# Window attention stage: three queue orders in the step of a group, on VectorE, GpSimd and TensorE

## Chip, cores and metric

One core of a Trainium2 chip runs the whole program. The metric is the device time of one execution in microseconds (us), as the median of several runs.

## The reference

The input is four images of 128 channels and 112 x 112 pixels. The program computes two residual blocks, one behind the other.

```
x = x + window_attention(group_norm(x))
x = x + linear_attention_block(group_norm(x))
```

The diff touches the first one. `group_norm` takes mean and variance over 4 channels and all pixels of an image, so an image's statistics must be complete before its first window is normalised. `window_attention` cuts the image into windows of 8 x 8 pixels, applies a layer norm over the 128 channels of each pixel, projects to q, k and v, and computes, for each of 8 heads of 16 channels,

```
scores = q k^T / 4
out = softmax(scores) v
```

Then it projects the heads' outputs with `w_out` and adds the result to the pixels. The second block (a linear attention, a 3 x 3 depthwise convolution, a feed-forward layer of 1024 channels) is the dense stage that follows the attention stage.

## The kernel before

An image stays in on-chip memory as `ximg`, 128 channels on the partitions and 112 x 112 pixels along them. It is cut into 14 strips of 8 rows. A strip has 14 windows, which are worked on as two groups: the even group (`gg` = 0) has four pairs of windows, 512 pixels, and the odd group (`gg` = 1) has three pairs, 384 pixels. Over four images there are 112 groups, numbered G.

The program is written by hand per engine: every engine has its own queue of instructions, and semaphores order the engines among themselves. All five engines walk the groups with `group_loop`. For each image the strips 1 to 11 are a hardware loop, and the strips 0, 12 and 13 are written out. In the loop the order in which an engine does the work of a step is exactly the order of the calls in its `step` function. The work is spread over several steps: in step G an engine works on groups G - 2 to G + 3.

The pieces that matter, with their lines:

- `gn_apply` (ScalarE, L634) writes normalised pixels `xg`; `ln_transpose` (TensorE, L1271) brings the pixels of a group to the partitions, into bank 5.
- `ln_stats` and `ln_moments` (VectorE, L932 and L940) give the mean and variance `lnmv` per pixel. `ln_rstd` (GpSimd, L517 and L519) adds an epsilon and takes the power -1/2: `lnve`, `lnrs`. `ln_norm` (VectorE, L947) writes the centred and scaled rows `xc`.
- `ln_back` (TensorE, L1277) transposes `xc` back; `xn_evac` (ScalarE, L642 and L644) writes `xn` and its high part, `xn_low` (GpSimd, L525) the low part.
- `project_q` and `project_k` are three matmuls each (L1282 to L1284) into banks 7 and 4, `project_v` (L1301) into bank 7. `q_evac` and `k_evac` (ScalarE, L650, L657, L659) and `v_evac` (VectorE, L958, tile `vx`) take them out. `cast_q` and `cast_k` (GpSimd, L540 and L533) make bfloat16 copies.
- `score_rows` (TensorE, L1319) multiplies the bfloat16 copies to find the row maxima, which `maxima` (VectorE, L965, tile `mx`) takes. It writes the four banks that `exps` of the group before reads, so it waits for `prob`.
- `score_cols` (L1334 and L1339) computes the scores transposed, with the maxima subtracted; `exps` (ScalarE, L666) writes `prob`; `attend` (L1350) multiplies by `vx`; `normalise` (VectorE, L977 and L981) divides by the sums and writes `oh`.
- `out_transpose` (TensorE, L1359) transposes `oh` into bank 4, `ot_evac` (ScalarE, L674) takes it out as `ot`, `out_project` (L1365) multiplies by the output weights into bank 4, `ob_evac` (ScalarE, L679) writes `ob`, and `residual` (GpSimd, L553) adds it to `ximg`.
- `strip_stats` (VectorE, L827, reading `ximg`) takes the statistics of a finished strip for the second block's norm, in odd steps.
- `next_stats` (VectorE, L827, reading `xs`) takes those of a strip of the next image for its first norm: two instructions over 448 pixels each. In the loop it runs once per strip, in the even step. Image 3 has none. SyncE loads `xs` (L409), one strip at a time, as soon as the strip before is summed; behind each load its queue holds the store and the reload of a finished strip (L417, L425), which wait for `strip_stats`.

Bank 4 is written in turn by `project_k`, `out_transpose` and `out_project`, so `out_transpose` must come behind `k_evac`. In the kernel before, it stands behind `score_rows`, whose wait for the cast of k covers that.

In step G of the even group the order was: on VectorE `maxima(G)`, half of `normalise(G - 1)`, `ln_stats(G + 2)`, the copy of the transposed maxima, `ln_moments(G + 2)`, the other half of `normalise(G - 1)`, `ln_norm(G + 2)`, `v_evac(G + 1)`, `next_stats`; on GpSimd `xn_low(G + 1)`, `residual(G - 2)`, `ln_rstd(G + 2)`, `cast_q(G + 1)`, `cast_k(G + 1)`.

Of the kernel before, what the change touches and what calls it, by code (L numbers as in the profile page):

```python
# [31 lines left out]
NIMG, C, H, W = 4, 128, 112, 112  # L32
# [18 lines left out]
GN_STRIP = 12  # L51
# [26 lines left out]
def build(nc, x_d, vec_d, fc1b_d, dw_d, wm_d, cm_d, w1_d, w2_d, sel_d, out_d):  # L78
    with ExitStack() as ctx:
# [3 lines left out]
        def sem(name):  # L83
            return ctx.enter_context(nc.semaphore(name))
# [151 lines left out]
        k_ready = sem("k_ready")  # L236
# [95 lines left out]
        def strip_back(i, s):  # L332
            return (i - 1, STRIPS - 1) if isinstance(s, int) and s == 0 else (i, s - 1)

        def norms_at(i):


            return ((0, i + 1),) * (i + 1 < NIMG) + ((1, i - 1),) * (i > 0)

        def at_norms(i, s):  # L340
            return isinstance(s, int) and s == GN_STRIP
# [40 lines left out]
        def hold(eng):  # L382

            eng.sem_inc(waits_passed, 1)
# [103 lines left out]
        def _(pool):  # L488
# [24 lines left out]
            def ln_rstd(G, gg):  # L513
                n = GROUP_PAIRS[gg]
                pool.wait_ge(lnmv_ready, G + 1)
                hold(pool)
                g.tensor_scalar_add(lnve[:, gg, 0:n], lnmv[:, gg, 0:n, 1], LN_EPS).then_inc(lnve_ready, 1)  # L517
                pool.wait_ge(lnve_ready, G + 1)
                g.tensor_tensor(lnrs[:, gg, 0:n], lnve[:, gg, 0:n], neghalf[:, 0:n], ALU.pow)\  # L519
                    .then_inc(lnrs_ready, 1)  # L520

            def xn_low(G, gg):
                n = P * GROUP_PAIRS[gg]
                pool.wait_ge(xn_ready, G + 1)
                g.tensor_tensor(xns[1][:, gg, 0:n], xn[:, gg, 0:n], xns[0][:, gg, 0:n].bitcast(F32),  # L525
                                ALU.subtract).then_inc(xnl_ready, 1)

            def cast_k(G, gg):

                n = GROUP_PAIRS[gg]  # L530
                pool.wait_ge(k_ready, G + 1)
                hold(pool)
                g.tensor_copy(k16[:, gg, 0:2 * n], kx[:, gg, 0:2 * n]).then_inc(k16_ready, 1)  # L533

            def cast_q(G, gg):

                n = GROUP_PAIRS[gg]
                pool.wait_ge(q_ready, G + 1)
                hold(pool)
                g.tensor_copy(q16[:, gg, 0:2 * n], qs[:, gg, 0:2 * n]).then_inc(q16_ready, 1)  # L540
# [8 lines left out]
            def residual(G, s, gg):  # L549
                pool.wait_ge(ob_ready, G + 1)  # L550
                hold(pool)
                xw = windows(s, gg)
                g.tensor_tensor(xw, xw, by_window(ob[:, gg, :], gg), ALU.add).then_inc(x1_ready, 1)  # L553

            def step(G, i, s, gg, near):
                ng = 1 - gg
                if near(1):
                    xn_low(G + 1, ng)
                if near(-2):
                    residual(G - 2, strip_back(i, s)[1], gg)  # L560
                if near(2):
                    ln_rstd(G + 2, gg)
                if near(1):
                    cast_q(G + 1, ng)
                    cast_k(G + 1, ng)
                if at_norms(i, s) and gg == 0:
                    gn_coef(i + 1, norms_at(i))
# [252 lines left out]
        def _(dve):  # L820
# [185 lines left out]
            def next_stats(i, n):  # L1006

                dve.wait_ge(xs_loaded, (i * STRIPS + n + 1) * 16)
                hold(dve)
                bn_halves(lambda h: gst1[:, bass.ds(n * 2 + h, 1), :].rearrange("p a c -> p (a c)"), xs)\  # L1010
                    .then_inc(xs_done, 1)

            def strip_stats(i, s, done):

                dve.wait_ge(x1_ready, done)
                hold(dve)
                bn_halves(lambda h: gst2[:, i % 2, bass.ds(s * 2 + h, 1), :].rearrange("p a c -> p (a c)"),
                          ximg[:, bass.ds(s * STRIP, STRIP)]).then_inc(x1_summed, 1)
# [10 lines left out]
            def step(G, i, s, gg, near):  # L1029
                ng = 1 - gg  # L1030
                norms = at_norms(i, s) and gg == 0
                if norms and i == 0:
                    late_scale()
                if norms:
                    norm_moments(norms_at(i))
                maxima(G, gg)
                if near(-1):
                    normalise(G - 1, ng, 1)
                if near(2):
                    ln_stats(G + 2, gg)  # L1040
                if norms:
                    norm_spread(i + 1, norms_at(i), 6)
                mt_evac(G, gg)
                if norms:
                    norm_variance(i + 1, norms_at(i), 6)
                if i + 1 < NIMG and isinstance(s, int) and s == 0:
                    next_stats(i, gg)
                if near(2):
                    ln_moments(G + 2, gg)
                if near(-1):  # L1050
                    normalise(G - 1, ng, 0)
                if gg == 1 and near(-2):
                    strip_stats(*strip_back(i, s), G - 1)
                if near(2):
                    ln_norm(G + 2, gg)
                if near(1):
                    v_evac(G + 1, ng)
                if i + 1 < NIMG:
                    if gg == 0 and not (isinstance(s, int) and (s == 0 or s >= GN_STRIP)):
                        next_stats(i, s + 2)  # L1060
                    if gg == 1 and isinstance(s, int) and s == 0:
                        next_stats(i, 2)
                if gg == 1 and i == 0 and isinstance(s, int) and s == STRIPS - 1:
                    late_low()
                if gg == 1 and i > 0 and isinstance(s, int) and s == STRIPS - 1:
                    dve.wait_ge(gcoef_ready, i + 2)
                    fold_norm(i - 1)
# [177 lines left out]
        def _(pe):  # L1245
# [63 lines left out]
            def score_rows(G, gg, reuse):  # L1309


                pe.wait_ge(q16_ready, G + 1)
                pe.wait_ge(k16_ready, G + 1)
                if reuse:
                    pe.wait_ge(prob_ready, G)
                for w in range(2 * GROUP_PAIRS[gg]):
                    t, w2 = w // 2, w % 2
                    for j in range(QUADS):
                        m = mm(bank[j][64 * w2:64 * w2 + 64, P * t:P * t + P], q16[quad_rows(j), gg, w, :],  # L1319
                               k16[quad_rows(j), gg, w, :, :].rearrange("p s k -> p (s k)"), start=True, stop=True)  # L1320
                m.then_inc(smax_mm, 1)
# [33 lines left out]
            def out_transpose(G, gg):  # L1355
                pe.wait_ge(oh_ready[0], G + 1)
                pe.wait_ge(oh_ready[1], G + 1)
                for t in range(GROUP_PAIRS[gg]):
                    m = tr(bank[4][:, P * t:P * t + P], oh[:, gg, P * t:P * t + P], cmat("ident"))  # L1359
                m.then_inc(ot_mm, 1)  # L1360
# [18 lines left out]
            def step(G, i, s, gg, near):  # L1379
                ng = 1 - gg  # L1380
                norms = at_norms(i, s) and gg == 0
                score_rows(G, gg, near(-1))
                if near(-2):
                    out_transpose(G - 2, gg)
                pe.wait_ge(v_ready, G + 1)
                if near(-1):
                    attend(G - 1, ng, 1)
                if near(2):
                    pe.wait_ge(xn_ready, G + 2)
                    ln_transpose(G + 2, gg)  # L1390
                if near(-2):
                    out_project(G - 2, gg)
                if near(-1):
                    attend(G - 1, ng, 0)
                if norms:
                    group_means(i + 1, norms_at(i), 6)
                    group_variances(i + 1, norms_at(i), 6)
                transpose_maxima(G, gg)
                if near(1):
                    pe.wait_ge(xnl_ready, G + 2)  # L1400
                    if near(-1):
                        pe.wait_ge(oh_ready[1], G)
                    project_q(G + 1, ng)
                    if near(-2):
                        pe.wait_ge(ob_ready, G - 1)
                    project_k(G + 1, ng)
                score_cols(G, gg)
                if near(1):
                    pe.wait_ge(q_ready, G + 2)
                    project_v(G + 1, ng)  # L1410
                if near(2):
                    ln_back(G + 2, gg)
# [242 lines left out]
```

## Time and profile before

| | |
|---|---|
| median of 3 runs | 2625.9 us (2620.97 to 2631.47) |
| the profiled execution | 2624.75 us |
| its span | 2623.0 us |
| TensorE matmul busy | 2475.6 us (94%) |
| VectorE busy | 2101.6 us (80%) |
| ScalarE busy | 2138.7 us (82%) |
| GpSimd busy | 1715.5 us (65%) |
| loads of `xs`, issue to landing | 3.3 us, median |

Times inside the profile are counted from the start of its span. A row of the timeline gives the start, the duration of a run of equal instructions, the engine (PE is TensorE, DVE is VectorE, ACT is ScalarE, POOL is GpSimd, SPq is SyncE's queue), the line, the operation with its tiles, the count, and in brackets how long the engine was idle before it and whose work released it. The attention stage ends at about 1085 us; the dense stage follows.

### The profile page before, as it was taken

How to read it: one execution, taken by the hardware profiler on the slowest of the kernel's cores; microseconds unless marked ns; L12 is line 12 of the kernel's file. 1: busy time of each engine (PE TensorE's matmuls, PEld its weight loads, DVE VectorE, ACT ScalarE, POOL GpSimd, SP SyncE). 2: the span in 40 equal slices, each digit the busy share in tenths (PEclk: the TensorE clock that was granted, in tenths of full speed). 3: DMA queues.
4: the chain of work that ended last, by engine and by line, in shares of the span. 5: the costliest groups of instructions: out<-in, count | busy, mean ns of one | idle time of the engine just before them, and what ended most of it. 6: DMA issues, size and time to landing. Idle time of an engine off the chain costs nothing.

```text
span 2623.0 us, 111004 instructions
## 1 busy us (share of the span) xinstructions
PE 2475.6 (94%) x45772; PEld 2095.5 (80%) x45772; DVE 2101.6 (80%) x4316; ACT 2138.7 (82%) x3757; POOL 1715.5 (65%) x1714
## 2 busy tenths in 40 slices
PE   3999799989998999899899999999999999999999
PEld 2677567766776777798788989889898898988988
DVE  6888688878887888667778888888888888888885
ACT  2777577767776777566599999999999999999998
POOL 2555455545555555566477777777777777777778
PEclk9999899999999999999999999999999999999999
DMA  4222122212221111244301011110111111100000
GB/s 153 72 84 77 45 91 72 80 57 93 77 70 53 51 56 56 88 138 122 91 29 42 31 42 43 39 42 32 42 43 39 42 35 39 43 25 21 21 18 25
DMA packets 55799, 152.27 MB, mean 58 GB/s; under 512 B 6608, under 2 KB 20944, under 8 KB 55632
## 3 DMA queue, kind: packets, MB, share of 16 engines
q1 hardware_dynamic: 55632, 149.93, 17.5%
q8 instruction: 119, 1.95, 0.3%
q14 instruction: 48, 0.39, 0.0%
HBM read 98.52 MB, written 51.38 MB: 57 GB/s over the span
## 4 chain that ended last, share of the span: by engine, by line
PE 80%; DVE 10%; ACT 3%; issue 3%; POOL 3%; DVEq 0%; DMA 0%; SPq 0%; POOLq 0%; ACTq 0%
PE bank L1282 10%; PE bank L1284 9%; PE bank L1283 9%; PE quad_banks L1282 8%; PE quad_banks L1284 8%; PE quad_banks L1283 8%; PE quad_banks L1339 4%; PE quad_banks L1440 3%; PE bank L1507 3%; DVE mx L965 3%; PE bank L1440 3%; PE bank L1350 2%; PE bank L1365 2%; PE bank L1301 2%; DVE gst L827 2%
## 5 line engine op out<-in xcount | busy, mean ns | idle before, releaser
L606 POOL TENSOR_TENSOR hl<-hf,hh 128x448 fp32r<-128x448 f32 x896 | 1025.2, 1155 | 308.0 <-ACT hf L788 301.9
L787 ACT ACTIVATE hh<-quad_banks,fc1i 128x448 fp32r<-128x448 f32 x896 | 583.8, 652 | 67.6 <-PE quad_banks L1284 61.9
L1165 DVE SCALAR_TENSOR_TENSOR bank<-oring,dw,bank 128x448 f32<-128x448 f32 x896 | 615.1, 687 | 20.0
L788 ACT ACTIVATE hf<-quad_banks,fc1i 128x448 f32<-128x448 f32 x896 | 585.0, 653 | 0.0
L1282 PE MATMUL quad_banks<-t1h,w_hi 128*128 128x448 f32 x896 | 365.7, 408 | 5.6 <-DVE t1l L1184 5.6
L1282 PE MATMUL bank<-hh,w_hi 128*128 128x448 f32 x896 | 328.2, 366 | 0.0
L1284 PE MATMUL bank<-hl,w_hi 128*128 128x448 f32 x896 | 327.9, 366 | 0.0
L1284 PE MATMUL quad_banks<-t1l,w_hi 128*128 128x448 f32 x896 | 327.7, 366 | 0.0
L1283 PE MATMUL bank<-hh,w_lo 128*128 128x448 f32 x896 | 327.3, 365 | 0.0
L1283 PE MATMUL quad_banks<-t1h,w_lo 128*128 128x448 f32 x896 | 326.8, 365 | 0.0
L525 POOL TENSOR_TENSOR xn_lo<-xn,xn_hi 128x512 fp32r<-128x512 f32 x112 | 128.9, 1151 | 246.8 <-ACT xn_hi L644 246.8
L553 POOL TENSOR_TENSOR ximg<-ximg,ob 128x512 f32 (+1 forms) x112 | 127.9, 1142 | 168.8 <-ACT ob L679 168.8
L965 DVE TENSOR_REDUCE mx<-quad_banks 128x32 bf16<-128x2048 f32 x112 | 226.8, 2025 | 12.6 <-PE quad_banks L1319 9.6
L666 ACT ACTIVATE prob<-quad_banks 128x2048 f32<-128x2048 f32 x112 | 186.4, 1664 | 52.0 <-PE quad_banks L1339 51.3
L1350 PEld LDWEIGHTS bank<-vx,prob 128*32 128x32 f32 x12544 | 131.9, 110 | 102.0 <-issue 91.0
L1282 PEld LDWEIGHTS quad_banks<-t1h,w_hi 128*128 128x128 f32 x896 | 168.8, 188 | 39.0 <-issue 26.5
L1283 PEld LDWEIGHTS quad_banks<-t1h,w_lo 128*128 128x128 f32 x896 | 168.8, 188 | 32.3 <-issue 20.4
L958 DVE COPY vx<-bank 64x512 f32<-64x512 f32 x224 | 139.0, 621 | 64.6 <-PE bank L1301 63.0
L1170 DVE TENSOR_TENSOR dwl<-bank,dwh 128x448 fp32r<-128x448 f32 x112 | 70.0, 625 | 144.5 <-ACT dwh L774 144.5
L947 DVE TENSOR_SCALAR xc<-bank,lnmv,lnrs 128x128 f32<-128x128 f32 x392 | 134.5, 403 | 60.9 <-POOL lnrs L519 60.9
L1284 PEld LDWEIGHTS bank<-hl,w_hi 128*128 128x128 f32 x896 | 168.3, 188 | 14.3
L1284 PEld LDWEIGHTS quad_banks<-t1l,w_hi 128*128 128x128 f32 x896 | 168.6, 188 | 13.4
(186 smaller groups left out, 5864.7 us busy)
## 6 DMA issues: line engine op xcount, KB each, us to landing
ximg<-x SPq DMA_DIRECT2D x112, 448.0 KB, 3.4
ximg<-x_in SPq DMA_DIRECT2D x56, 448.0 KB, 3.4
x<-ximg SPq DMA_DIRECT2D x56, 448.0 KB, 2.5
y_out<-yb SPq DMA_DIRECT2D x112, 224.0 KB, 1.9
xs<-x_in SPq DMA_DIRECT2D x42, 448.0 KB, 3.3
wm<-wm_in SPq DMA_DIRECT2D x1, 512.0 KB, 5.2
w1f<-w_in SPq DMA_DIRECT2D x1, 512.0 KB, 8.6
w<-w_in SPq DMA_DIRECT2D x1, 512.0 KB, 9.6
```

Of the source, the lines that this page charges most:

```text
L606: g.tensor_tensor(hl[:, k, :], hf[:, k, :], hh[:, k, :].bitcast(F32), ALU.subtract).then_inc(hl_ready, 1)
L666: a.activation(prob[:, :, 0:n // 64].rearrange("p j w q -> p j (w q)"), quad_banks[:, :, 0:n], ACT.Exp)\
L787: a.activation(hh[:, j, :], p, ACT.Gelu, bias=bias)
L788: a.activation(hf[:, j, :], p, ACT.Gelu, bias=bias).then_inc(hf_ready, 1)
L958: m = d.tensor_copy(vx[64 * e:64 * e + 64, gg, 0:2 * n, :, (HD + 1) * e:(HD + 1) * e + HD], src)
L965: d.tensor_reduce(dst, quad_banks[:, :, 0:P * n].rearrange("p j (e k) -> p j e k", k=64), AX.X, ALU.max)\
L1165: m = d.scalar_tensor_tensor(acc, src, dw[:, k:k + 1], acc, ALU.mult, ALU.add)
L1282: mm(out, w[0], x[0], start=start, stop=False)
L1283: mm(out, w[1], x[0], start=False, stop=False)
L1284: return mm(out, w[0], x[1], start=False, stop=stop)
L1350: m = mm(bank[6 + h][32 * q:32 * q + 32, c:c + VCOLS], prob[:, j, w, 32 * (q % 2):32 * (q % 2) + 32], vx[:, gg, w, j, :], start=True, stop ...
L1440: m = mm(bank[2 + cc][:, 2 * P * t:2 * P * t + 2 * P], x[:, sp, c], w.rearrange("p a b -> p (a b)"), start=(k == 0), stop=(k == 2))
```

## The change

Three calls change their places in the `step` functions.

- VectorE: in even steps of the loop, `next_stats` goes from behind `v_evac` to ahead of `ln_norm`. In strip 0 nothing changes.
- GpSimd: in even steps, `ln_rstd(G + 2)` goes ahead of `residual(G - 2)`. In odd steps it stays behind.
- TensorE: in odd steps, `out_transpose(G - 2)` goes ahead of `score_rows(G)`, with a wait on `k_ready` of its own. In even steps it stays behind.

```diff
@@ -556,9 +556,11 @@
                 ng = 1 - gg
                 if near(1):
                     xn_low(G + 1, ng)
+                if gg == 0 and near(2):
+                    ln_rstd(G + 2, gg)
                 if near(-2):
                     residual(G - 2, strip_back(i, s)[1], gg)
-                if near(2):
+                if gg == 1 and near(2):
                     ln_rstd(G + 2, gg)
                 if near(1):
                     cast_q(G + 1, ng)
@@ -1051,15 +1053,14 @@
                     normalise(G - 1, ng, 0)
                 if gg == 1 and near(-2):
                     strip_stats(*strip_back(i, s), G - 1)
+                if i + 1 < NIMG and gg == 0 and not (isinstance(s, int) and (s == 0 or s >= GN_STRIP)):
+                    next_stats(i, s + 2)
                 if near(2):
                     ln_norm(G + 2, gg)
                 if near(1):
                     v_evac(G + 1, ng)
-                if i + 1 < NIMG:
-                    if gg == 0 and not (isinstance(s, int) and (s == 0 or s >= GN_STRIP)):
-                        next_stats(i, s + 2)
-                    if gg == 1 and isinstance(s, int) and s == 0:
-                        next_stats(i, 2)
+                if i + 1 < NIMG and gg == 1 and isinstance(s, int) and s == 0:
+                    next_stats(i, 2)
                 if gg == 1 and i == 0 and isinstance(s, int) and s == STRIPS - 1:
                     late_low()
                 if gg == 1 and i > 0 and isinstance(s, int) and s == STRIPS - 1:
@@ -1379,9 +1380,14 @@
             def step(G, i, s, gg, near):
                 ng = 1 - gg
                 norms = at_norms(i, s) and gg == 0
-                score_rows(G, gg, near(-1))
+                if gg == 0:
+                    score_rows(G, gg, near(-1))
                 if near(-2):
+                    if gg == 1:
+                        pe.wait_ge(k_ready, G + 1)
                     out_transpose(G - 2, gg)
+                if gg == 1:
+                    score_rows(G, gg, near(-1))
                 pe.wait_ge(v_ready, G + 1)
                 if near(-1):
                     attend(G - 1, ng, 1)
```

## Rows read from the trace of the kernel before

**Rows 1.** Windows: start:end, length, busy us (instructions) per engine, PEclk, DMA share, GB/s

```profile
356.16:513.27 157.11, 149.57 (x5645) 113.51 (x5643) 139.21 (x369) 120.80 (x163) 87.86 (x108) 1.00 0.24 79
...
873.54:1027.12 153.58, 147.91 (x5643) 112.84 (x5643) 129.51 (x351) 120.77 (x163) 87.64 (x108) 1.00 0.16 54
```

**Rows 2.** Timeline (start, us, instruction, idle before <- releaser), image 1, VectorE and GpSimd

```profile
410.63 0.69 ACT L679 ACTIVATE ob<-bank,vec 128x512 f32<-128x512 f32 x1 [1.22 <-PE bank L1365]
...
411.61 1.28 POOL L553 TENSOR_TENSOR ximg<-ximg,ob 128x512 f32 x1 [1.69 <-ACT ob L679]
...
412.24 0.38 DVE L940 BATCH_NORM_AGGREGATE lnmv<-lnst 128x2 f32<-128x6 f32 x4
...
412.80 0.42 DVE L981 TENSOR_TENSOR oh<-bank,rden 128x256 f32<-128x256 f32 x1
...
412.85 0.23 POOL L517 TENSOR_SCALAR lnve<-lnmv 128x4 f32<-128x4 f32 x1
...
413.17 1.03 POOL L519 TENSOR_TENSOR lnrs<-lnve,neghalf 128x4 f32<-128x4 f32 x1
...
414.16 0.50 POOL L540 CAST q<-qs 128x384 bf16<-128x384 f32 x1
...
414.23 1.37 DVE L947 TENSOR_SCALAR xc<-bank,lnmv,lnrs 128x128 f32<-128x128 f32 x4 [1.01 <-POOL lnrs L519]
...
414.61 0.83 POOL L533 CAST k<-kx 128x768 bf16<-128x768 f32 x1
...
415.52 1.12 DVE L958 COPY vx<-bank 64x384 f32<-64x384 f32 x2
...
416.66 1.15 DVE L827 BATCH_NORM_STATS2 gst<-xs 128x448 f32 x2
...
417.85 1.76 DVE L965 TENSOR_REDUCE mx<-quad_banks 128x24 bf16<-128x1536 f32 x1
```

**Rows 3.** Timeline, the same strip: TensorE and ScalarE

```profile
414.62 1.88 ACT L666 ACTIVATE prob<-quad_banks 128x2048 f32<-128x2048 f32 x1 [0.62 <-PE quad_banks L1339]
...
415.66 0.66 PE L1277 MATMUL bank<-cm,xc 128*128 128x128 f32 x4 [0.23 <-DVE xc L947]
...
416.64 0.37 PE L1319 MATMUL quad_banks<-k,q 32*64 32x128 bf16 x24 [0.33 <-ACT prob L666]
...
416.94 0.55 PE L1359 MATMUL bank<-cm,oh 128*128 128x128 f32 x3
...
417.71 0.59 ACT L674 ACTIVATE ot<-bank,vec 128x384 f32<-128x384 f32 x1
...
420.38 0.47 PE L1282 MATMUL bank<-xn_hi,pw_hi 128*128 128x512 f32 x1 [0.20 <-DVE oh L981]
```

**Rows 4.** Timeline, the same place in a strip of image 3

```profile
964.91 1.88 ACT L666 ACTIVATE prob<-quad_banks 128x2048 f32<-128x2048 f32 x1 [0.62 <-PE quad_banks L1339]
...
966.94 0.37 PE L1319 MATMUL quad_banks<-k,q 32*64 32x128 bf16 x24 [0.33 <-ACT prob L666]
...
967.40 1.76 DVE L965 TENSOR_REDUCE mx<-quad_banks 128x24 bf16<-128x1536 f32 x1 [0.47 <-PE quad_banks L1319]
...
968.80 0.81 PE L1365 MATMUL bank<-ot,wm 128*128 128x384 f32 x2
...
970.28 0.48 PE L1282 MATMUL bank<-xn_hi,pw_hi 128*128 128x512 f32 x1
```

**Rows 5.** Timeline, the odd half before: strip statistics beside the power

```profile
404.04 0.42 DVE L981 TENSOR_TENSOR oh<-bank,rden 128x256 f32<-128x256 f32 x1
...
404.38 0.88 POOL L519 TENSOR_TENSOR lnrs<-lnve,neghalf 128x3 f32<-128x3 f32 x1
...
404.39 1.15 DVE L827 BATCH_NORM_STATS2 gst<-ximg  x2
...
405.46 1.04 DVE L947 TENSOR_SCALAR xc<-bank,lnmv,lnrs 128x128 f32<-128x128 f32 x3
```

**Rows 6.** Timeline of SyncE, strip 0 of image 1

```profile
331.94 5.64 SPq L409 DMA_DIRECT2D xs<-x_in  x2
```

## The prediction

> **What bounds the kernel now.** I read the table of engines first, then the busy slices: TensorE is busy 94% of the span, but in the attention stage (to about 1085 us) TensorE, VectorE and ScalarE all show gaps, so no engine's sum is the answer there. The second half of the span, the dense stage, is not touched by the diff. Then I took two stretches by windows, each of nine whole strips from the maxima of one even step (`gg` = 0) to those of another: images 0 to 2, which also gather the next image's statistics, need 157.11 / 9 = 17.46 us a strip; image 3, which has no next image, needs 153.58 / 9 = 17.06 us, with the same matmuls and a granted clock of 1.00, the 2.4 GHz level, in both [rows 1]. The difference, 0.39 us a strip, is the mark for the first part of the change: the statistics alone are 1.15 us of VectorE [rows 2], so two thirds of them are hidden already.
>
> Last I followed the chain of waits through one strip in order of time. In the even step it runs: output evacuation `ob` (ends 411.32), residual sum on GpSimd (411.61), variance root (412.85 and 413.17), centred rows `xc` (414.23, after 1.01 us of idle VectorE), `vx` (415.52), statistics of the next image (416.66), maxima (417.85) [rows 2]; then TensorE starts the next projection at 420.38, released by VectorE's `oh` [rows 3]. In image 3 the same projection is released by TensorE's own queue, and the maxima wait 0.47 us for the score rows, which wait 0.33 us for `prob` [rows 4]. I measure from the start of `prob`: projection after 420.38 - 414.62 = 5.76 us in images 0 to 2, after 970.28 - 964.91 = 5.37 in image 3. The rest of the strip is the same in both, 17.46 - 5.76 = 11.70 and 17.06 - 5.37 = 11.69, so this stretch is where the change is worth something.
>
> **Part by part.**
> *Variance root ahead of the residual (even step).* Nothing is added, two instructions pass one. The moments end at 412.24 + 0.38 = 412.62; the root starts at 412.85, 0.23 later [rows 2]. A wake-up of GpSimd after a wait costs about that anyway (`ob` end to residual: 411.61 - 411.32 = 0.29), so between 0 and 0.2 us is won by itself; I take 0. What it does is take the residual off this path. What is queued behind: the residual, then both casts. The residual occupies GpSimd from 411.61 to 412.85, 1.24 us by spacing. New order: powers from 413.17; next instruction 0.99 later (414.16); residual to 415.40; cast of q, 0.45, to 415.85; cast of k, 0.83, ends 416.68 instead of 415.44 [rows 2]. Nobody waits for the residual before the strip statistics, half a strip later. The score rows wait for the casts: 416.68 + 0.14 (as `prob` end 416.50 to score rows 416.64 [rows 3]) = 416.82, against 416.64 now.
>
> *Statistics ahead of `xc` and `vx` (even step).* They fill the 1.01 us in which VectorE waits for the powers. The odd half shows this very order: `oh` to statistics 0.35, statistics to `xc` 1.07 [rows 5]. Put behind `oh` at 412.80 this gives `xc` at 412.80 + 0.35 + 1.07 = 414.22, while the powers release it at 414.23 [rows 2]. So `xc` and `vx` keep their times and VectorE is free at 415.52 + 1.12 = 416.64, not 417.82. If the cover were gone it would cost the 1.15 back. The added hazard is that `xc` and `vx` now queue behind the wait for the load of `xs`. That load is issued when the statistics before end, in the loop nearly a strip ahead; only in strip 1 is it near: the second load of [rows 6] is through its issue at 331.94 + 5.64 = 337.58, lands 3.3 us later by the page's median, about 341, and strip 1 asks for it not long after. Cost 0 to 1 us in each of three strips; I take 0. On SyncE the next load leaves 416.66 - 413.15 = 3.5 us sooner; its queue then waits for the strip sum as before.
>
> *Output transposition ahead of the score rows (odd step).* Nothing is added but a wait on k's evacuation; the cast of k, which needs the same, starts at 414.61 [rows 2], so that wait is always past, and `oh` of two groups back is older still. The three transpositions (0.55 us with the last one's tail; what follows may start a little sooner, so 0.48 as my estimate, between 0.3 and 0.55 [rows 3]) move into the hole in which TensorE waits for `prob`. The transposition of `xc` starts at 415.66 and takes 0.62 of 0.66 before the next can start: 416.28. Output transposition to 416.76; score rows at 416.82 by the casts. They start 0.18 later than now, but the work behind them starts at about 417.2 in place of 416.94 + 0.48 = 417.4.
>
> *The sum.* Maxima: score rows + 0.46 (967.40 - 966.94 [rows 4]) = 417.28, VectorE being free; they are at 417.85 now, so 0.57 sooner. VectorE then allows the projection 420.38 - 417.85 = 2.53 later [rows 2, 3]: 419.81, or 5.19 after `prob`. TensorE's own queue allows it at image 3's 5.37 or sooner by what the transpositions save. What is late next is ScalarE: the output projection of image 3 starts 968.80 - 964.91 = 3.89 after `prob`, and it can't start before `ot`, which ends at 417.71 + 0.59 = 418.30, plus 0.14, so 3.82 [rows 3, 4]. By starts that leaves 0.07; as the transpositions ahead of it still stream past its start, up to 0.2; at least 0. I take 0.10, near the row's 0.07. Projection: 5.27, against 5.76 and 5.37. Each image has 11 strips in the loop. Images 0 to 2: 33 x (0.39 + 0.10) = 16.2 us; image 3: 11 x 0.10 = 1.1. The twelve unrolled strips keep their order of statistics and have stalls of their own; 0, with 0 to 0.3 each as bounds. Together 17.3 us. The profiled execution took 2624.75 us: 2607.4. The median of the runs is 1.15 above that execution, so 2608.6.
>
> **The rivals.**
> *B, the casts take it back.* The sum uses spacings on GpSimd. By durations instead, with the 0.29 of set-up that the residual shows after a wait: 414.20 + 0.29 + 1.28 + 0.50 + 0.83 = 417.10, score rows at 417.24, maxima 417.70, projection 420.23 [rows 2 to 4]. That leaves 0.15 x 33 = 5 us, and in image 3 the score rows come 2.62 after `prob`, so the projection 2.62 + 0.46 + 2.53 = 5.61, 0.24 later than now: -2.6. Net 2.4 us: 2623.5, no measurable change. For it: the residual's address hangs on the strip register. Against it: behind the powers GpSimd took the cast after 0.99, inside their 1.03 [rows 2], so set-up seems to pass beside the work. The Trainium skill (Perfetto Trace Analysis, GPSIMD Engine Instruction) calls GpSimd spans unreliable and times them from start to start; by that rule the sum stands, by the durations this rival does.
>
> *C, slower: the powers can't run beside the statistics.* The statistics now sit on VectorE exactly while GpSimd takes the powers. Did one hold the other up for its whole length, the powers would start at about 414.25, 1.1 us late, and with them `xc`, the residual, the casts: score rows 417.92, `xn` and `ot` 1.1 later, output projection at 418.44 + 1.1 = 419.54, the main projection 970.28 - 968.80 = 1.48 behind it at 421.02, 0.64 later than now: 33 x 0.64 = 21 us, median 2647. It decides from about 0.4 us of lateness on, as 5.27 + 0.4 nears 5.76. Against it: in the other half statistics (404.39, 1.15 us) and powers (404.38, 0.88 us) already run side by side, and the statistics take 1.15 there as they do alone [rows 2, 5]. The Trainium skill (SBUF — State Buffer, SBUF: two separate sides) says that VectorE and GpSimd share a port pair which an instruction can hold exclusively, VectorE only in its two-port modes or with two inputs in SBUF; by that rule this would happen if the statistics were such an instruction, and the rows of the other half say that they are not.
>
> *D, the change doesn't do what it says.* Were the statistics still ahead of the maxima because `xs` is late in every strip, VectorE would stand as long as it does now and nothing changes: 2626. Against it: `xs` is asked for 3.5 us sooner, but its load also leaves 3.5 us sooner.
>
> **How the numbers follow.** A, the forecast, 0.66, its gain 13 to 25 us: 12.9 is image 3's rate for 33 strips, 25 adds 0.2 instead of 0.1 in 44 strips and 0.3 in twelve. B 0.22 and D 0.02. C 0.07. 0.03 for what I don't see. The measurement of this kernel tells about 0.5%, 13 us, from no change, and that is A's lower end: the runs shown lie between 2620.97 and 2631.47, so a true gain of 13 to 15 may read as none. Of A I give 0.61 to faster and 0.05 to same; B and D add 0.24 and the rest 0.02 to same, C and the last 0.01 to slower. Range: from A's best, 2601, down 1 for the median's scatter, to B's 2623.5 less the little that its tail holds: 2600 to 2622.
>
> **What would show it.** Right: strips of images 0 to 2 at about 16.97 us and of image 3 at 16.96; `xc` still released by the powers with almost no idle VectorE ahead of it; `xs` statistics between `oh` and `xc`; the score rows of the odd step released by the cast of k or by TensorE's queue; the projection no longer released by `oh`. Wrong: an idle of TensorE ahead of the score rows that names GpSimd's cast and is over 0.3 us (B), powers that start late or last longer than 1.03 us beside the statistics (C), image 3 slower than 17.06, or a strip 1 that waits for `xs`.

## The result, and the profile after

The changed kernel takes 2607.84 us (median of 9 runs, 2604.74 to 2609.93), beside 2620.65 for the kernel before (9 runs, 2616.00 to 2631.47). The ratio is 0.9948, with a 95% interval of 0.9937 to 0.9959: 0.5% faster, about 13 us, where 17.3 us were forecast. The median of before from nine runs lies 5 us under that of the three runs that the forecast started from, so that the forecast time, 2608.6, came out closer than the forecast gain, by luck.

The profiled execution took 2604.95 us with a span of 2603.2. The windows of the same nine strips as in [rows 1], image 1 first and image 3 below:

```profile
347.11:500.38 153.27, 148.27 (x5645) 113.28 (x5643) 138.56 (x369) 120.86 (x163) 87.47 (x108) 1.00 0.25 81
853.98:1007.29 153.31, 148.30 (x5643) 113.25 (x5643) 129.75 (x352) 120.85 (x163) 87.45 (x108) 1.00 0.16 54
```

Images 0 to 2 now run at 153.27 / 9 = 17.03 us a strip, 0.43 less than before, and image 3 at 153.31 / 9 = 17.03, 0.03 less. VectorE is busy 8.8 us longer in the upper window, which holds the statistics of the next image, and the windows last equally long: these statistics cost nothing any more.

The even step of one strip of image 1, on GpSimd and VectorE, as the timeline of the changed kernel has it. It answers to [rows 2]:

```profile
402.43 0.23 POOL L517 TENSOR_SCALAR lnve<-lnmv 128x4 f32<-128x4 f32 x1 [2.89 <-DVE lnmv L942]
...
402.74 1.03 POOL L519 TENSOR_TENSOR lnrs<-lnve,neghalf 128x4 f32<-128x4 f32 x1
...
402.76 1.15 DVE L829 BATCH_NORM_STATS2 gst<-xs 128x448 f32 x2
...
403.74 1.27 POOL L553 TENSOR_TENSOR ximg<-ximg,ob 128x512 f32 x1
...
403.83 1.35 DVE L949 TENSOR_SCALAR xc<-bank,lnmv,lnrs 128x128 f32<-128x128 f32 x4
...
405.41 0.83 POOL L533 CAST k<-kx 128x768 bf16<-128x768 f32 x1
...
406.81 1.76 DVE L967 TENSOR_REDUCE mx<-quad_banks 128x24 bf16<-128x1536 f32 x1 [0.58 <-PE quad_banks L1320]
```

The new order is there: root, residual, casts on GpSimd; statistics, then `xc` on VectorE. GpSimd now waits 2.89 us for the moments instead of 1.69 for `ob`. The statistics start at 402.76, the powers at 402.74; `xc` follows both at 403.83 and shows no idle time ahead of it, where [rows 2] had 1.01 us. The maxima are now 0.58 us late by the score rows, not by VectorE's own queue.

TensorE and ScalarE in the same strip, which answers to [rows 3] and [rows 4]:

```profile
404.24 1.88 ACT L668 ACTIVATE prob<-quad_banks 128x2048 f32<-128x2048 f32 x1 [0.62 <-PE quad_banks L1340]
...
405.73 0.49 PE L1360 MATMUL bank<-cm,oh 128*128 128x128 f32 x3
...
406.34 0.37 PE L1320 MATMUL quad_banks<-k,q 32*64 32x128 bf16 x24
...
406.68 0.77 ACT L646 ACTIVATE xn_hi<-bank,vec 128x512 fp32r<-128x512 f32 x1
...
407.34 0.58 ACT L676 ACTIVATE ot<-bank,vec 128x384 f32<-128x384 f32 x1
...
407.58 0.54 PE L1272 MATMUL bank<-cm,xg 128*128 128x128 f32 x3 [0.17 <-ACT xn_hi L646]
...
407.98 0.30 PEld L1366 LDWEIGHTS bank<-ot,wm 128*128 128x128 f32 x2
407.98 0.91 PE L1366 MATMUL bank<-ot,wm 128*128 128x384 f32 x2
...
408.82 0.77 PE L1351 MATMUL bank<-vx,prob 128*32 128x34 f32 x64
...
409.56 0.48 PE L1283 MATMUL bank<-xn_hi,pw_hi 128*128 128x512 f32 x1
```

The output transposition (405.73) runs ahead of the score rows (406.34), and no wait stands at either. But a new wait has come two places later: the transposition of `xg` (407.58) is released by ScalarE's high part of `xn`, which ends at 406.68 + 0.77 = 407.45. From `prob` to the projection it is 409.56 - 404.24 = 5.32 us, against 5.76 before in images 0 to 2 and 5.37 in image 3.

Outside the loop nothing can be read off one pair of traces. The eleven written-out strips between maxima (strips 0, 12 and 13 of each image) take 236.2 us in the trace of before and 232.9 in that of after, and between 230.4 and 239.2 in the traces of all the runs below. The first strip of the loop scatters as well over these traces, from 17.9 to 22.5 us. The other ten repeat: nine run at the rate of the windows, and the last, which is longer, moves with them (20.55 us before and 20.09 after in image 0).

### The profile page after: what moved, and what is told of

The parts are those of the page before. It is cut to its first block, busy times and chain, and to the rows that moved or that the text cites. A ratio compares the mean times of both kernels' runs of the same rounds, so it can differ in the third digit from the quotient of the medians.

```text
span 2603.2 us, 111004 instructions
## 1 busy us (share of the span) xinstructions
PE 2462.8 (95%) x45772; PEld 2088.9 (80%) x45772; DVE 2099.2 (81%) x4316; ACT 2139.0 (82%) x3757; POOL 1713.3 (66%) x1714
## 4 chain that ended last, share of the span: by engine, by line
PE 84%; DVE 6%; issue 4%; ACT 4%; DMA 1%; POOL 0%; SPq 0%; DVEq 0%; POOLq 0%; ACTq 0%
PE bank L1283 10%; PE bank L1285 10%; PE bank L1284 10%; PE quad_banks L1283 8%; PE quad_banks L1285 8%; PE quad_banks L1284 8%; PE quad_banks L1340 6%; PE bank L1351 3%; PE bank L1513 3%; PE quad_banks L1446 3%; PE bank L1366 3%; PE bank L1446 3%; PE bank L1302 2%; PE bank L1272 2%; DVE mx L967 1%
## 5 line engine op out<-in xcount | busy, mean ns | idle before, releaser
L1284 PEld LDWEIGHTS bank<-hh,w_lo 128*128 128x128 f32 x896 | 168.3, 188 | 12.9
L1283 PEld LDWEIGHTS bank<-hh,w_hi 128*128 128x128 f32 x896 | 168.3, 188 | 12.8 <-POOL hl L608 0.4
```

The source lines that it names most:

```text
L1283: mm(out, w[0], x[0], start=start, stop=False)
L1284: mm(out, w[1], x[0], start=False, stop=False)
```

## The experiments

Theory 1: the place of the statistics carries the gain, and the other two parts are worth little by themselves. Its rival: the three parts only work together, because the residual would hold the root and with it `xc` back as soon as VectorE gets early. The first four runs shared a chip, and so did the next four and the last three. The diffs are cut to the calls that move, without their conditions. In each fence the row of image 1 stands first, that of image 3 second, nine strips each, in the columns of [rows 1]; a single row is image 1's.

### The statistics alone

```diff
 # VectorE, even step
+    next_stats(i, s + 2)
     ln_norm(G + 2, gg)
     v_evac(G + 1, ng)
-    next_stats(i, s + 2)
```

> Only the statistics move. Theory 1 (their place alone carries the gain; the root is as early with the residual ahead of it, since the moments end only 0.2 us before it): strips of images 0 to 2 fall from 17.46 to 17.07, image 3's rate of before; image 3 stays at 17.06; the maxima of the odd half wait for the score rows, which wait for prob. Total gain some 12 us. Rival (the residual ahead of the root holds xc back as soon as VectorE gets early, so that the parts only work together): images 0 to 2 stay at 17.3 or more.

```profile
352.98:506.57 153.59, 147.92 (x5645) 112.87 (x5643) 138.70 (x369) 120.81 (x163) 87.61 (x108) 1.00 0.25 81
855.20:1008.78 153.58, 147.91 (x5643) 112.87 (x5643) 129.49 (x351) 120.76 (x163) 87.63 (x108) 1.00 0.16 54
```

17.07 and 17.06, as theory 1 had it; ratio to before 0.9952 (0.9937 to 0.9967). The timeline shows why the root's place doesn't matter:

```profile
408.50 0.23 POOL L517 TENSOR_SCALAR lnve<-lnmv 128x4 f32<-128x4 f32 x1
...
408.80 1.15 DVE L827 BATCH_NORM_STATS2 gst<-xs 128x448 f32 x2
...
408.82 1.03 POOL L519 TENSOR_TENSOR lnrs<-lnve,neghalf 128x4 f32<-128x4 f32 x1
...
409.88 1.37 DVE L947 TENSOR_SCALAR xc<-bank,lnmv,lnrs 128x128 f32<-128x128 f32 x4
...
412.29 0.37 PE L1318 MATMUL quad_banks<-k,q 32*64 32x128 bf16 x24 [0.33 <-ACT prob L666]
```

The root still comes behind the residual, at 408.50 and 408.82, and the statistics stand beside the powers at 408.80. `xc` starts at 409.88 without idle time. The score rows are released by `prob`, as in [rows 4].

### The output transposition alone

```diff
 # TensorE, odd step
+    pe.wait_ge(k_ready, G + 1)
+    out_transpose(G - 2, gg)
     score_rows(G, gg, near(-1))
-    out_transpose(G - 2, gg)
```

> Only the output transposition moves. Theory 1: images 0 to 2 stay at 17.46, because VectorE, late by the statistics, releases the projection through oh; image 3 falls to 17.03, the changed kernel's rate, because ScalarE's high part of xn releases the next transposition. Rival (the transposition carries part of the gain by itself): images 0 to 2 at 17.40 or less.

```profile
354.72:511.76 157.04, 149.79 (x5645) 113.89 (x5643) 139.15 (x370) 120.81 (x163) 87.89 (x108) 1.00 0.25 79
866.76:1020.05 153.29, 148.25 (x5643) 113.29 (x5643) 129.51 (x352) 120.79 (x163) 87.60 (x108) 1.00 0.16 54
```

17.45 in image 1, as before, and 17.03 in image 3, where no statistics are in the way. One run took 2617.6 us.

### The root alone

```diff
 # GpSimd, even step
+    ln_rstd(G + 2, gg)
     residual(G - 2, strip_back(i, s)[1], gg)
-    ln_rstd(G + 2, gg)
     cast_q(G + 1, ng)
```

> Only the variance root moves. Theory 1: nothing won, as the root starts at most 0.03 us sooner; the residual now delays the casts by 1.2 us and so the score rows of the odd half by some 0.15: image 3 rises from 17.06 to 17.2; images 0 to 2 stay at 17.46, since VectorE's maxima come later than the score rows anyway. Rival (the root is what was late): images 0 to 2 at 17.2 or less.

```profile
352.14:509.05 156.91, 149.74 (x5645) 113.61 (x5643) 139.38 (x369) 120.79 (x163) 87.50 (x108) 1.00 0.25 79
867.63:1021.93 154.30, 147.94 (x5643) 112.93 (x5643) 129.68 (x351) 120.69 (x163) 87.31 (x108) 1.00 0.16 54
```

17.43 in image 1, 0.02 less than before: the root starts 0.20 us behind the end of the moments and not 0.23. Image 3 rises from 17.06 to 17.14, half of what was expected. The score rows of image 3 show where it comes from:

```profile
944.37 0.37 PE L1321 MATMUL quad_banks<-k,q 32*64 32x128 bf16 x24 [0.45 <-POOL k L533]
```

They now wait 0.45 us for the cast of k, in place of 0.33 for `prob` [rows 4]. One run took 2621.22 us.

### Statistics and transposition, without the root

The diffs of the first two runs together.

> Statistics and transposition move, the root stays behind the residual. Theory 1: all strips of the loop at 17.03, as with all three parts; the score rows are released by prob or by TensorE's own queue instead of coming 0.1 us later with the cast of k; total as the changed kernel, gain 13 us. Rival (the root's place is needed): images 0 to 2 at 17.2 or more, gain under 8 us.

```profile
351.69:504.95 153.26, 148.16 (x5645) 113.22 (x5643) 138.73 (x369) 120.86 (x163) 87.60 (x108) 1.00 0.25 81
```

17.03, and the same in image 3, as with all three parts. Five runs give 0.9943 (0.9930 to 0.9957), which can't be told from the changed kernel's 0.9948. The root's move adds nothing, and theory 1 stands.

### Statistics and root, without the transposition

> Statistics and root move, the output transposition stays behind the score rows. If the root's move costs what it cost alone in image 3 (0.08 us a strip, through the casts and the score rows), all loop strips are at 17.14, in images 0 to 2 as in image 3. If it costs nothing once the statistics are out of the way, they are at 17.06.

```profile
351.86:506.19 154.33, 147.94 (x5645) 112.92 (x5643) 138.42 (x370) 120.76 (x163) 87.33 (x108) 1.00 0.25 80
```

17.15, and the same in image 3: the root's move costs 0.08 us a strip when the score rows stand first in TensorE's queue. The score rows of image 1 here, and the transposition of `xg` in the run before this one, which has the early output transposition and no move of the root:

```profile
411.48 0.37 PE L1320 MATMUL quad_banks<-k,q 32*64 32x128 bf16 x24 [0.44 <-POOL k L533]
...
412.17 0.54 PE L1270 MATMUL bank<-cm,xg 128*128 128x128 f32 x3 [0.25 <-ACT xn_hi L644]
```

The score rows come 2.11 us after `prob` here and just as late, 2.10, in the changed kernel. What hides the cost there is the next wait: with the output transposition out of the way, TensorE waits for the high part of `xn`, 0.25 us without the root's move and 0.17 with it, and the transposition of `xg` starts 3.34 us after `prob` in both. One run took 2616.11 us.

### All of the second attend half early

Theory 2 asks what bounds the changed kernel: ScalarE's chain from `prob` over `xn` and its high part to `ot`. If so, work that needs none of these must fit into TensorE's hole for nothing.

```diff
 # TensorE, odd step, on the changed kernel
     attend(G - 1, ng, 1)
+    attend(G - 1, ng, 0)
     ln_transpose(G + 2, gg)
     out_project(G - 2, gg)
-    attend(G - 1, ng, 0)
```

> The changed kernel, and in odd steps all of the second attend half goes ahead of the transposition of xg and the output projection. Theory 2 (ScalarE's chain prob, xn, high part, ot is what bounds the changed kernel: TensorE idles ahead of the transposition for the high part, and the output projection waits for ot): the hole is filled, the next projection starts some 0.2 us sooner, but ob is ready 0.3 us later and with it residual, strip statistics and xc, whose slack of about 0.3 is then used up; strips at 16.85 to 17.0. Rival (VectorE's oh or the casts bound it, ScalarE's chain has slack): 17.03 or more.

Here the row of image 1 alone; image 3 is at the same rate.

```profile
349.74:500.92 151.18, 146.02 (x5645) 112.65 (x5643) 138.30 (x370) 119.66 (x163) 87.00 (x108) 1.00 0.26 82
```

16.80, 0.05 under the range that was expected: the slack of `ob` was not used up. From the waits of the same stretch (who waited for whom; total, times, longest):

```profile
PE bank L1283 <- DVE oh L983: 1.6, 9, 0.2
```

The projection now waits for VectorE's `oh` in each of the nine strips. The same answer names GpSimd's low part of `xn` at the load of its weights, but in the strip after 406 us that is done at 410.77, `oh` at 411.14, and the projection starts at 411.29. One run took 2611.12 us.

### Half of it early

`attend` gets bounds on its pairs. In odd steps the first pair of the second half goes ahead, and the second pair stays where it was.

```diff
 # TensorE, odd step, on the changed kernel
     attend(G - 1, ng, 1)
+    attend(G - 1, ng, 0, 0, 1)
     ln_transpose(G + 2, gg)
     out_project(G - 2, gg)
-    attend(G - 1, ng, 0)
+    attend(G - 1, ng, 0, 1, 2)
```

> The changed kernel, and in odd steps the first pair of the second attend half (32 of 64 matmuls) goes ahead of the transposition of xg. Theory 2: the hole is filled while ob keeps its time; strips at 16.83 to 16.88, 44 of them, 7 to 9 us less than the changed kernel, ratio to before about 0.992. Rival (ScalarE's chain has slack): 17.03, no gain on the changed kernel.

```profile
349.37:500.53 151.16, 147.72 (x5644) 113.58 (x5643) 138.35 (x370) 120.86 (x163) 87.45 (x108) 1.00 0.26 82
854.65:1005.86 151.21, 147.65 (x5643) 113.57 (x5643) 129.52 (x352) 120.85 (x163) 87.46 (x108) 1.00 0.16 54
```

16.80 in both, 0.03 under the range that was expected, and the same rate as with the whole half early. Ratio to before 0.9915 (0.9897 to 0.9932). TensorE and ScalarE in the odd step:

```profile
408.24 1.03 PE L1351 MATMUL bank<-vx,prob 128*32 128x34 f32 x96
...
408.29 0.78 ACT L646 ACTIVATE xn_hi<-bank,vec 128x512 fp32r<-128x512 f32 x1
...
409.21 0.55 PE L1272 MATMUL bank<-cm,xg 128*128 128x128 f32 x3
...
410.36 0.42 DVE L983 TENSOR_TENSOR oh<-bank,rden 128x256 f32<-128x256 f32 x1
...
410.93 0.47 PE L1283 MATMUL bank<-xn_hi,pw_hi 128*128 128x512 f32 x1
```

The 96 matmuls of `attend` last past the end of the high part (408.29 + 0.78 = 409.07), and the transposition at 409.21 waits for nobody. The hole is filled with 32 matmuls that had been in the queue behind it, and each strip is 0.23 us shorter. The output projection starts 3.74 us after `prob`, as in the changed kernel, with more work ahead of it and less behind it. Theory 2 stands: ScalarE's chain was the bound. The next one shows too: `oh` ends at 410.78 and the projection starts 0.15 later, as it does in the run before, where `oh` releases it.

### The same without the root

> As the run before, with the root back behind the residual. Theory 2, with the root's move worth nothing: 16.78 to 16.88, as fast or 0.05 faster, because the score rows no longer come 0.08 later with the cast of k. Rival (with the hole filled, the root's earlier place begins to pay): slower than the run before by 0.05 or more.

```profile
350.03:500.64 150.61, 147.88 (x5644) 113.02 (x5643) 138.47 (x369) 120.79 (x163) 87.43 (x108) 1.00 0.26 82
849.22:999.84 150.62, 147.86 (x5643) 113.03 (x5643) 129.39 (x351) 120.82 (x163) 87.41 (x108) 1.00 0.16 55
```

16.73 and 16.74, 0.06 less than with the root ahead, a little under the range again; ratio to before 0.9904 (0.9884 to 0.9924). The same place of a strip, first with the root ahead (the run before):

```profile
405.85 1.88 ACT L668 ACTIVATE prob<-quad_banks 128x2048 f32<-128x2048 f32 x1 [0.62 <-PE quad_banks L1340]
...
407.01 0.83 POOL L533 CAST k<-kx 128x768 bf16<-128x768 f32 x1
...
407.94 0.37 PE L1320 MATMUL quad_banks<-k,q 32*64 32x128 bf16 x24
```

and then with the root behind the residual (this run):

```profile
406.27 0.83 POOL L533 CAST k<-kx 128x768 bf16<-128x768 f32 x1
...
406.31 1.88 ACT L666 ACTIVATE prob<-quad_banks 128x2048 f32<-128x2048 f32 x1 [0.62 <-PE quad_banks L1338]
...
408.34 0.37 PE L1318 MATMUL quad_banks<-k,q 32*64 32x128 bf16 x24
...
410.76 0.42 DVE L981 TENSOR_TENSOR oh<-bank,rden 128x256 f32<-128x256 f32 x1
...
411.33 0.47 PE L1281 MATMUL bank<-xn_hi,pw_hi 128*128 128x512 f32 x1
```

With the root ahead the cast of k ends at 407.01 + 0.83 = 407.84, the score rows start 0.10 later, 2.09 after `prob`. Without, the cast is through at 407.10, and the score rows come 2.03 after `prob`. These 0.06 us go on through the maxima and `oh`, which ends 4.93 and 4.87 us after `prob`, to the projection, 5.08 and 5.02 after it, and they are the whole difference of the rates: once the hole is filled, the late casts are no longer hidden, and the root's move costs a little.

### The best version beside the changed kernel

> The changed kernel once more, as the partner of the next run on the same chip. Ratio to before 0.994 to 0.996, loop strips 17.03.

> Statistics, output transposition and half attend early, root behind the residual, timed beside the changed kernel. If the strips of the loop carry the difference, 44 x (17.03 - 16.74) = 13 us less than the run before: ratio to before 0.989 to 0.991. If the written-out strips give it back, no difference to the run before.

The changed kernel: 2606.55 us, ratio 0.9945 (0.9929 to 0.9960). The version with statistics, transposition and half attend, root behind the residual: 2599.37 us, ratio 0.9914 (0.9897 to 0.9931). Its strips of image 1:

```profile
350.41:501.02 150.61, 147.89 (x5644) 112.95 (x5643) 138.56 (x369) 120.80 (x163) 87.64 (x108) 1.00 0.26 82
```

16.73 again, so the ten strips of each image that repeat give 40 x 0.29 = 11.6 us, and the medians differ by 7.2, between the two cases that were expected. In the two profiled executions the eleven written-out strips and the four first strips of the loop took 316.2 us in this version and 308.2 in the changed kernel. They took 311.8 in the earlier run of this same version, so part of it belongs to the execution and not to the kernel. A strip of that kind, strip 0 of image 1, first in the changed kernel's run and then in this version's:

```profile
308.24:329.21 20.97, 16.31 (x557) 12.52 (x557) 17.55 (x45) 12.30 (x16) 9.50 (x12) 0.92 0.18 51
306.47:330.27 23.80, 18.74 (x557) 15.07 (x557) 17.47 (x46) 12.30 (x16) 8.04 (x11) 0.71 0.14 42
```

The granted clock, 1.00 (the 2.4 GHz level) in the strips that repeat, was 0.92 and 0.71 on average here, and the same 557 matmuls were busy for 16.31 and 18.74 us. Over all the runs, longer times of such a strip tend to go with a lower clock; which of the two comes first is not shown. A cost of the half attend is not excluded either: its four runs with the early transposition took 311.8 to 321.8 us in these fifteen strips, the others 306.7 to 313.8. No run of this version (2596.88 to 2602.05 us) was as slow as the fastest of the changed kernel beside it (2605.09), so it beats both kernels.

### Half attend without the early transposition

> Statistics and half attend early, but the output transposition again behind the score rows. Theory 2: TensorE then waits for prob ahead of the score rows and finds no hole later, so the half attend fills nothing: 17.06, as with the statistics alone; the early transposition is what turns one wait into another that the half attend can fill. Rival (the half attend helps by itself): 16.9 or less.

```profile
352.83:506.24 153.41, 147.75 (x5644) 112.63 (x5643) 138.55 (x369) 120.73 (x163) 87.41 (x108) 1.00 0.25 81
```

17.05, and the same in image 3, 0.02 under the statistics alone. The half attend is worth 0.30 us a strip with the early transposition and next to nothing without it: TensorE then waits for `prob` ahead of the score rows, and a wait can only be filled by work that stands ahead of it in the queue. One run took 2610.97 us.

## Why the prediction was right, and where it was off

**What bounds the kernel, and the statistics.** This was right. The comparison of image 3 with images 0 to 2 gave 0.39 us a strip, and the statistics alone brought images 0 to 2 to image 3's rate. The reasoning from the odd half, that statistics between `oh` and `xc` end when the powers end, held: 1.07 us from their start to `xc`, in both places.

**The root.** Taken at 0 of 0 to 0.2. Alone it was worth 0.02 us a strip in images 0 to 2. The cost that the step named, casts 1.24 us later, came to 0.08 a strip in image 3. In the changed kernel it is hidden, as the sum had it, though behind a wait that the sum did not have, that for the high part of `xn`: the score rows came 2.10 us after `prob` and not the 2.20 forecast.

**The term that was mis-sized.** It is the 0.10 us by which TensorE's own queue was to pass image 3's rate in all 44 strips of the loop. It measured 0.04 in images 0 to 2 and 0.03 in image 3. That ScalarE is late next was right. What was off is the room that its chain leaves: 0.07 by starts, 0.10 as taken, 0.05 as measured. The step looked at the output projection's wait for `ot` only; `ln_transpose` stands ahead of that projection and waits for the high part of `xn`, one place earlier in ScalarE's order. In the trace of before, image 3:

```profile
968.70 0.30 PEld L1365 LDWEIGHTS bank<-ot,wm 128*128 128x128 f32 x2
...
969.54 0.77 PE L1350 MATMUL bank<-vx,prob 128*32 128x34 f32 x64
```

The projection does start 3.74 us after `prob` and not 3.89; it then lasts 0.91 us, not 0.81, and the `attend` behind it starts 4.58 after `prob`, which is only 0.05 sooner than image 3's 969.54 - 964.91 = 4.63. By the load of its weights (PEld) the projection is 0.05 sooner too, 3.74 against 968.70 - 964.91 = 3.79. The estimate took the earlier start of one row for an earlier end. Which of the two waits holds the projection is not separated: the load stands 0.06 us behind the end of `ot` and 0.40 behind the start of the transposition of `xg`. The two half-attend runs show that ScalarE's chain holds it: it starts 3.74 after `prob` in them as well, and 0.23 us a strip came free once work from behind it stood ahead of it.

**The sum.** The sum counted eleven strips of an image, but the first one of the loop does not hold the rate. With ten strips the forecast would have been 30 x 0.49 + 10 x 0.10 = 15.7 us in place of 17.3, and with the term as measured it is 30 x 0.43 + 10 x 0.03 = 13.2. The medians differ by 12.8, and the ratio's interval, 0.41 to 0.63% of 2620.65, is 10.7 to 16.5 us. What the other strips add is inside that: they scatter by more than the rest of the sum.

**The rivals.** B, the casts take it back, was wrong: GpSimd went from the powers to the residual in 1.00 us (402.74 to 403.74), so its set-up passes beside the work, and spacings were the right measure. The Trainium skill (Perfetto Trace Analysis, GPSIMD Engine Instruction) times GpSimd so, and this trace agrees with it. The sign of B, a wait of over 0.3 us for the cast, shows only where the transposition stays late (0.45 us with the root alone, 0.44 with statistics and root), and it costs 0.08 us a strip there. C, the powers held up by the statistics, was wrong: they take 1.03 us beside the statistics and the statistics 1.15, as before. By the rule on the shared port pair (the Trainium skill, SBUF — State Buffer, SBUF: two separate sides) this is what two instructions look like of which neither keeps the other out. D was wrong: in the loop `xs` made nobody wait, in strip 1 either. The one wait for it in the trace is 1.02 us in strip 0 of image 0, where the order is the old one.

**The chances.** Faster had 0.61, with a gain of 13 to 25 us. The measured 12.8 us lie at the lower end of that, where images 0 to 2 reach image 3's rate and little more is won. That the time came out 0.8 us from the forecast one is luck: the forecast gain was 4.5 us too large and the starting point 5 us too high.

## What to carry to other kernels

When an image, a layer or a head of the same kernel lacks the work that you mean to hide, its rate tells what hiding that work can win: here 0.39 of the 0.43 us a strip. Filling a wait helps until the next wait behind it in the same queue: go on down the queue past the first one that you find, and look for work that depends on neither. Here the wait for `prob` gave way to one on ScalarE's chain, and that one to `oh`. Parts of one change should be run apart: here one part carried it, one was worth 0.03 us a strip until a later reorder used it, and one cost 0.06 to 0.08 wherever no other wait hid it.

## What was not expected of the hardware

The start of a TensorE row is not a promise of its end: the output projection started 0.15 us sooner after `prob` than in image 3 before, and what stood behind it only 0.05. I had read the starts as the measure. In the trace of before the load of the weights starts 0.10 us ahead of the matmul (968.70 and 968.80); in the changed kernel both start at 407.98, and the matmul's row is 0.10 longer. The start of the load was the better measure in these two traces; that it is so in general is not shown.
